# LSTM with a residual over 256 steps: rows two blocks ahead, a second transposed x tile, half the cell state in PSUM

**Trace summary.** How to read it: one execution, slowest core, us unless ns; L and a number is a source line. 1 busy time by engine, 2 the same in 40 slices (tenths; PEclk the granted TensorE clock), 3 DMA queues, 4 the chain that set the end, 5 groups by cost and what they waited for, 6 DMA issues and landing times.

```text
span 518.8 us, 72726 instructions
## 1 busy us (share of the span) xinstructions
PE 478.8 (92%) x33339; PEld 416.4 (80%) x33339; DVE 321.3 (62%) x1732; ACT 358.2 (69%) x2694; POOL 77.0 (15%) x284
## 2 busy tenths in 40 slices
PE   8699698999999999999999999898999989999992
PEld 7578687887878788887878878787887878788882
DVE  1356476666667666665766666576766667576762
ACT  1457477776767777776777777676777767677772
POOL 5001011111111111111111111111111111111110
PEclk9879799999999999999999999999999999999997
DMA  5000000000000000000000000000000000000000
GB/s 188 8 12 14 8 7 14 5 12 7 9 11 6 15 6 12 8 10 10 7 13 5 13 8 10 10 8 13 5 13 7 10 10 6 12 1 9 2 8 11
DMA packets 41933, 7.06 MB, mean 14 GB/s; under 512 B 41069, under 2 KB 41373, under 8 KB 41885
## 3 DMA queue, kind: packets, MB, share of 16 engines
q1 hardware_dynamic: 41416, 5.03, 6.2%
q10 hardware_dynamic: 468, 1.61, 0.9%
HBM read 4.50 MB, written 2.10 MB: 13 GB/s over the span
## 4 chain that ended last, share of the span: by engine, by line
PE 79%; DMA 6%; ACT 4%; DVE 4%; issue 3%; SPq 3%; ACTq 0%; POOL 0%; DVEq 0%
PE gates_ps L418 60%; PE proj_ps L451 18%; DMA rows<-in_x_dram 5%; SPq L172 2%; ACT tanh_c L272 1%; DVE xT L324 1%; DMA wx<-in_L_cond_Wx_dram 1%; DVE h L352 1%; SPq L176 1%; ACT scan L264 1%; DVE states L344 1%; PE gates_ps L482 1%; ACT o_gate L268 1%; ACT f_gate L260 1%; ACT hist L252 1%
## 5 line engine op out<-in xcount | busy, mean ns | idle before, releaser
L418 PEld LDWEIGHTS gates_ps<-h,wh 128*32 128x32 f32 x32768 | 327.3, 110 | 60.5 <-DVE h L352 53.0
L418 PE MATMUL gates_ps<-h,wh 128*32 128x32 f32 (+1 forms) x32768 | 356.4, 193 | 11.0 <-issue 4.3
L260 ACT ACTIVATE f_gate<-gates_ps 128x8 f32<-128x8 f32 x512 | 90.4, 177 | 101.7 <-PE gates_ps L418 101.7
L340 DVE TENSOR_TENSOR scan<-f_gate,states 128x8 f32<-128x8 f32 x512 | 82.1, 160 | 98.8 <-ACT f_gate L260 98.8
L451 PE MATMUL proj_ps<-xT,wx_piece 128*128 128x128 f32 x512 | 126.9, 330 | 16.9 <-POOL signal L223 16.9
L220 POOL COPY wx_piece<-wx 128x128 f32<-128x128 f32 x256 | 69.6, 298 | 408.5 <-DVE xproj L317 400.0
L344 DVE TENSOR_TENSOR_SCAN states<-scan 128x24 f32<-128x24 f32 x512 | 108.4, 212 | 27.1 <-ACT scan L264 1.2
L272 ACT ACTIVATE tanh_c<-states 128x8 f32<-128x8 f32 x512 | 108.8, 213 | 20.5 <-DVE states L344 19.1
L352 DVE TENSOR_TENSOR h<-o_gate,tanh_c 128x8 f32<-128x8 f32 x512 | 85.9, 168 | 31.1 <-ACT tanh_c L272 3.2
L264 ACT ACTIVATE scan<-gates_ps 128x16 f32<-128x16 f32 x512 | 98.7, 193 | 3.7
L451 PEld LDWEIGHTS proj_ps<-xT,wx_piece 128*128 128x128 f32 x512 | 77.3, 190 | 28.7 <-POOL signal L223 18.4
(11 more groups left out here) (43 smaller groups left out, 33.1 us busy)
## 6 DMA issues: line engine op xcount, KB each, us to landing
rows<-in_x_dram SPq DMA_DIRECT2D x240, 8.0 KB, 1.6
out_dram<-rows SPq DMA_DIRECT2D x240, 8.0 KB
wx<-in_L_cond_Wx_dram ACTq DMA_DIRECT2D x2, 512.0 KB, 6.7
wh<-in_L_cond_Wh_dram SPq DMA_DIRECT2D x1, 512.0 KB, 6.1
wh<-in_L_cond_Wh_dram ACTq DMA_DIRECT2D x1, 512.0 KB, 8.8
rows<-in_x_dram SPq DMA_DIRECT2D x16, 2.0 KB
out_dram<-rows SPq DMA_DIRECT2D x16, 2.0 KB
rows<-in_x_dram SPq DMA_DIRECT2D x16, 6.0 KB
```

What stands on the lines that cost most here:

```text
L260: nc.scalar.activation(f_gate[:, c:c + 1, :], preact(t, 2 * c, 1), ACT.Sigmoid).then_inc(f_ready[c], 1)
L340: nc.vector.tensor_tensor(scan_add(c)[:, 2, :], f_gate[:, c, :], c_of(c), ALU.mult).then_inc(scan_ready[c], 1)
L418: last = nc.tensor.matmul(gates_ps[U * a:U * (a + 1), bank, at:at + N * (z1 - z0)], wh[:, c, col:col + U], h[:, c, z0:z1, :].rearrange("p ...
```

**Timings so far.**

| what | value |
|---|---|
| time, median of 3 runs | 519.14 us (518.79 to 519.52) |
| the profiled execution's own time | 520.61 us |
| its span in the trace | 518.8 us |
| PE busy, matmuls | 478.8 us, 92% |
| ACT busy | 358.2 us, 69% |
| DVE busy | 321.3 us, 62% |
| POOL busy | 77.0 us, 15% |
| mean granted PE clock | 0.976 of full |
| chain of waits, by engine | PE 79%, DMA 6%, ACT 4%, DVE 4%, issue 3%, SP issuing 3% |

**Task.**

```python
# x: (8, 256, 256), h0 = cond: (8, 256), Wx, Wh: (256, 1024), b: (1024,)
xW = einsum('ntd,dk->ntk', x, Wx) + b;  c = 0
for t in range(256):
    a = xW[:, t] + h @ Wh
    i, f, o = sigmoid(a[:, :H]), sigmoid(a[:, H:2*H]), sigmoid(a[:, 2*H:3*H])
    g = tanh(a[:, 3*H:])
    c = f * c + i * g
    h = o * tanh(c)
    out[:, t] = x[:, t] + h
```

**Patch.** Row loads are issued two per step in the first half of a block, so that they are all out by step 8, and the loads of blocks 1 and 2 move to second halves. `turn_x` moves from the last step of a block to step 12 and writes `xT_next`; GpSimd copies `xT_next` to `xT` at the start of the next block. GpSimd now waits in each step for the second half of h before it copies weights, and its go signal in even steps is a memset that waits for the copied projection. The cell state of c = 1 lies in PSUM. The last four steps' h are transposed by TensorE, added to x by one VectorE operation, and stored by two transfers, one by SyncE and one by ScalarE. At the start the first load of `wh` waits for the first half of `wx`, VectorE takes five of the eight first projections (it took four), and one warm-up matmul is left out.

```diff
+        xT_next = sb("xT_next", [P, NQ, NC, U])
         hist = sb("hist", [P, NQ, NC, EACH, BLOCK])
+        hist_last = sb("hist_last", [P, NC, N, REST])
+        y_last = sb("y_last", [N * REST, D])
...
+        def states_of(c):
+            return (states[:, :], turn_ps[:, 512 - 3 * N:512])[c]
+
         def c_of(c):
-            return states[:, c, :].rearrange("p (n e) -> p e n", e=3)[:, 2, :]
+            return states_of(c).rearrange("p (n e) -> p e n", e=3)[:, 2, :]
...
-        BY_DVE, BY_ACT = FIRST_ORDER[0:NC * 2], FIRST_ORDER[NC * 2:NM]
+        BY_DVE, BY_ACT = FIRST_ORDER[0:5], FIRST_ORDER[5:NM]
...
+            sp.wait_ge(wx_loaded[0], 16)
             sp.dma_start(wh[:, 0, :], Wh[0:P, :]).then_inc(wh_loaded, 16)
...
-                    for blk in (1, 2, 3) if k == 0 else (k + 3,):
-                        if blk <= NBLK:
-                            load_rows(blk, s)
+                    if s < BLOCK // 2 and k + 3 <= NBLK:
+                        for i in range(2):
+                            load_rows(k + 3, 2 * s + i)
+                    if s >= BLOCK // 2 and k < 2:
+                        for i in range(2):
+                            load_rows(k + 1, 2 * s - BLOCK + i)
                     if s >= BLOCK // 2:
                         sp.wait_ge(rows_ready, k + 1)
                         for i in range(2):
                             store_rows(k, 2 * s - BLOCK + i)
-            sp.wait_ge(rows_ready, NBLK + 1)
-            for i in range(PARTS):
-                store_rows(NBLK, i)
-            sp.wait_ge(rows_stored, 16 * PARTS * (NBLK + 1))
+                    if s == 0 and k == NBLK - 1:
+                        sp.dma_start(y_last[:, :], x[:, T - REST:T, :]).then_inc(last_loaded, 16)
+            sp.wait_ge(last_ready, 1)
+            sp.dma_start(out[0:N // 2, T - REST:T, :], y_last[0:N // 2 * REST, :]).then_inc(rows_stored, 16)
+            sp.wait_ge(rows_stored, 16 * (PARTS * NBLK + 2))
...
-                if t % NC == 0:
-                    pool.wait_ge(xproj_ready, BLOCK + t)
+                pool.wait_ge(h_ready[1], t + 1)
+                if t % BLOCK == 0 and 0 < t < T - BLOCK:
+                    pool.wait_ge(piece_done, NM + t)
+                    pool.wait_ge(xT_set, t // BLOCK + 1)
+                    nc.gpsimd.tensor_copy(xT[:, :, :, :], xT_next[:, :, :, :]).then_inc(xT_moved, 1)
                 m, c = divmod(t % (NM * NC), NC)
                 copied = nc.gpsimd.tensor_copy(wx_piece[t % BODY][:, :], wx[:, c, P * m:P * (m + 1)])
-                if t % BLOCK == 0:
-                    pool.wait_ge(xT_set, min(t // BLOCK + 1, NBLK - 1))
-                    nc.gpsimd.memset(signal[:, t // BLOCK:t // BLOCK + 1], 0.0).then_inc(piece_go, 1)
+                if t % NC == 0:
+
+                    pool.wait_ge(xproj_ready, BLOCK + t)
+                    if t == 0:
+                        pool.wait_ge(xT_set, 1)
+                    nc.gpsimd.memset(signal[:, t:t + 1], 0.0).then_inc(piece_go, 1)
                 else:
                     copied.then_inc(piece_go, 1)
...
-                at = (BODY * group - LEAD) % BLOCK
-                if at == 0:
-                    act.wait_ge(h_turned, (BODY * group - LEAD) // BLOCK + 1)
+                blk, at = divmod(BODY * group - LEAD, BLOCK)
+                if at == 0 and blk < NBLK - 1:
+                    act.wait_ge(h_turned, blk + 1)
                 for c in range(NC):
-                    last = nc.scalar.copy(hist[:, :, c, :, at:at + BODY],
-                                          h[:, c, :, :].rearrange("p t (q e) -> p q e t", q=NQ))
+                    if blk < NBLK - 1:
+                        last = nc.scalar.copy(hist[:, :, c, :, at:at + BODY],
+                                              h[:, c, :, :].rearrange("p t (q e) -> p q e t", q=NQ))
+                    else:
+                        last = nc.scalar.copy(hist_last[:, c, :, at:at + BODY], h[:, c, :, :].rearrange("p t n -> p n t"))
...
+            act.wait_ge(last_ready, 1)
+            act.dma_start(out[N // 2:N, T - REST:T, :], y_last[N // 2 * REST:N * REST, :]).then_inc(rows_stored, 16)
...
+                if blk > 3:
+                    dve.wait_ge(xT_moved, blk - 3)
+                nc.vector.transpose(squares(xT_next[:, :, :, :]), squares(rows[:, blk, :, :, :])).then_inc(xT_set, 1)
...
-                    nc.vector.tensor_tensor_scan(states[:, c, :], scan[:, c, 0, :], scan[:, c, 1, :], 0.0, ALU.mult, ALU.add
+                    nc.vector.tensor_tensor_scan(states_of(c), scan[:, c, 0, :], scan[:, c, 1, :], 0.0, ALU.mult, ALU.add
...
-                    if s == BLOCK - 1 and k + 3 <= NBLK:
+                    if s == BLOCK - 4 and k + 3 <= NBLK:
                         turn_x(k + 3)
                     if s == 4:
                         turn_h(k)
                     if s == 6:
                         add_h(k)
-            turn_h(NBLK)
-            add_h(NBLK)
+            dve.wait_ge(last_loaded, 16)
+            dve.wait_ge(last_turned, 1)
+            nc.vector.tensor_tensor(y_last[:, :], turn_ps[0:N * REST, 0:D], y_last[:, :], ALU.add).then_inc(last_ready, 1)
...
-            warm_up(3)
+            warm_up(2)
...
+            pe.wait_ge(hist_ready, T // BODY)
+            for c in range(NC):
+                last = nc.tensor.transpose(turn_ps[0:N * REST, P * c:P * (c + 1)],
+                                           hist_last[:, c, :, :].rearrange("p n t -> p (n t)"), ident[:, :])
+            last.then_inc(last_turned, 1)
```

More of the change, by code:

```diff
@@ L30, in lstm_residual_kernel @@
     NQ = N // EACH
+    REST = (T - LEAD) % BLOCK
     BANKS = 6
@@ L73, in lstm_residual_kernel @@
         xT = sb("xT", [P, NQ, NC, U])
+        xT_next = sb("xT_next", [P, NQ, NC, U])
         hist = sb("hist", [P, NQ, NC, EACH, BLOCK])
+        hist_last = sb("hist_last", [P, NC, N, REST])
+        y_last = sb("y_last", [N * REST, D])
         h_rows = sb("h_rows", [P, NQ, NC, U])
-        signal = sb("signal", [1, NBLK])
+        signal = sb("signal", [1, T])
         xproj_first = sb("xproj_first", [P, FIRST, STEP])
@@ L83, in lstm_residual_kernel @@
         scan = sb("scan", [P, NC, 2, 3 * N])
-        states = sb("states", [P, NC, 3 * N])
+        states = sb("states", [P, 3 * N])
         tanh_c = sb("tanh_c", [P, NC, N])
@@ L126, in lstm_residual_kernel @@
         rows_loaded = [sem(f"rows_loaded{i}") for i in range(4)]
+        last_loaded = sem("last_loaded")
         rows_stored = sem("rows_stored")
+        last_turned = sem("last_turned")
+        last_ready = sem("last_ready")
         edges_set = sem("edges_set")
@@ L137, in lstm_residual_kernel @@
         xT_set = sem("xT_set")
+        xT_moved = sem("xT_moved")
         piece_go = sem("piece_go")
@@ L215, in _ @@
             for t in range(T):
+                pool.wait_ge(h_ready[1], t + 1)
[3 more added lines that the diff above has]
+                    nc.gpsimd.tensor_copy(xT[:, :, :, :], xT_next[:, :, :, :]).then_inc(xT_moved, 1)
+                m, c = divmod(t % (NM * NC), NC)
+                copied = nc.gpsimd.tensor_copy(wx_piece[t % BODY][:, :], wx[:, c, P * m:P * (m + 1)])
                 if t % NC == 0:
                     pool.wait_ge(xproj_ready, BLOCK + t)
-                m, c = divmod(t % (NM * NC), NC)
-                copied = nc.gpsimd.tensor_copy(wx_piece[t % BODY][:, :], wx[:, c, P * m:P * (m + 1)])
-                if t % BLOCK == 0:
-                    pool.wait_ge(xT_set, min(t // BLOCK + 1, NBLK - 1))
-                    nc.gpsimd.memset(signal[:, t // BLOCK:t // BLOCK + 1], 0.0).then_inc(piece_go, 1)
+                    if t == 0:
+                        pool.wait_ge(xT_set, 1)
+                    nc.gpsimd.memset(signal[:, t:t + 1], 0.0).then_inc(piece_go, 1)
                 else:
@@ L275, in _ @@
             act.wait_ge(zeros_set, 1)
-            nc.scalar.activation(o_gate[:, :, :], states[:, :, 0:N], ACT.Sigmoid)
+            nc.scalar.activation(o_gate[:, 0, :], states[:, 0:N], ACT.Sigmoid)
             act.wait_ge(bias_set, 2)
@@ L323, in turn_x @@
                 dve.wait_ge(rows_loaded[blk % 4], 16 * PARTS * (blk // 4 + 1))
-                nc.vector.transpose(squares(xT[:, :, :, :]), squares(rows[:, blk, :, :, :])).then_inc(xT_set, 1)
+                if blk > 3:
+                    dve.wait_ge(xT_moved, blk - 3)
+                nc.vector.transpose(squares(xT_next[:, :, :, :]), squares(rows[:, blk, :, :, :])).then_inc(xT_set, 1)
             def turn_h(blk):
-                dve.wait_ge(hist_ready, BLOCK // BODY * blk + 1 if blk < NBLK else T // BODY)
+                dve.wait_ge(hist_ready, BLOCK // BODY * blk + 1)
                 nc.vector.transpose(squares(h_rows[:, :, :, :]), hist[:, :, :, :, :].rearrange("p q c e t -> p (q c e t)")
@@ L360, in step @@
                 hidden(1)
-            nc.vector.memset(states[:, :, :], 0.0).then_inc(zeros_set, 1)
+            nc.vector.memset(states[:, :], 0.0).then_inc(zeros_set, 1)
```

(3 more changed lines are left out.)

**Predicted.** Inside a block TensorE and the recurrence together were taken to bound the kernel, at block ends the late row loads. 519.1 - 20 + 1 - 5.5 = 494.6 us; with a little from fewer GpSimd collisions 494, range 488 to 501.

**After the run.** The edit saved 5.8% of the run time.

The changed kernel took 488.69 us (median of 4 runs, 488.52 to 489.64) against 518.96 us, a ratio of 0.9424 with a 95% interval of 0.9402 to 0.9447. That is 30.3 us less.

The account below looks back on a forecast made before the run.

Parts of the forecast that it names:

- the main cause: At the block ends: VectorE's wait for the last row loads goes, 13 ends at 1.2 us and the first at 4.1, 20 us.
- GpSimd's added copy: At the start of a block: the copy to xT takes about 0.6 us, ending just before the projection; 1 us taken back.
- The steps: Steps inside a block, 1.81 us each: a little gained from fewer GpSimd collisions, taking the sum from 494.6 to 494 us.
- The end: Behind the last step: TensorE transposes, one add and two stores end near 513.3 instead of 518.8, saving 5.5 us.
- The start: Before the first steps: neutral, weights only reordered; a TensorE wait for x rows may eat what an earlier wx gives.
- The rival, state in PSUM slowing VectorE: VectorE's scan and product through PSUM: 0.11 us longer per step, 28 us over 256 steps, 522 us; chance of slower 0.03.

**Why the prediction was right.**

I forecast 494 us, 25 us less than before; measured were 488.69, 30.3 us less. The direction, the range of 488 to 501 and the main cause were right; the gain was put too low by 5 us, and the time lies only 0.7 us above the lower bound.

- **The main cause is the late row loads.** I put their removal at 20 us: 13 block ends at 1.2 us and the first at 4.1. With the loads moved alone, the kernel before went from 516.4 to 497.4 us, so they are 19.0 of the 30 us. In the kernel before, the last of a block's 16 loads went out when the projection of its last step was done (the projection is the piece of input projection with which each step ends); VectorE's transpose of x waited for that load, and behind it came GpSimd's go signal and TensorE's next projection. With the loads early a block of 16 steps fell from 30.17 to 28.90 us. I had not counted that the first end cost some 1.6 us beyond its wait: two steps behind it ran at TensorE's lower clock, which the early loads also ended.
- **GpSimd's added copy: I took back 1 us; it costs nothing.** I estimated 0.6 us for copying xT and an end 1.3 us into the step, just before the projection is due. The copy took 0.40 us, the signal was out 0.94 us into the step and the projection started at 1.30. That slack depends on the new place: with GpSimd waiting for the copied projection again, the copy fell on VectorE's product (about 0.25 us instead of 0.17), and the two steps around a block end took 1.85 and 1.84 us instead of 1.79.
- **The steps: this is the term that was mis-sized most.** I put it at "a little", 0.6 us; it was 3.8. That is by how much the blocks behind the first are shorter in the trace of the changed kernel than in that of the kernel with the loads alone moved: 28.67 us a block against 28.90 in the median, of which 0.13 lie in the 14 steps inside a block and 0.10 at its end. My 1.81 us a step held for every second step before; the others took 1.79, and after the change all do, which is TensorE's own 1.37 for the gates and 0.42 for the projection. I had read that TensorE and the way through ScalarE and VectorE to h end together, but counted no gain from pulling h some 20 ns ahead. Two parts of the change do that: GpSimd's copies no longer meet the first scan (0.21 us instead of 0.23), and the state of the second half lies in PSUM, where ScalarE's tanh reads it in 178 ns instead of 213. Each alone is nearly enough: inside a block, 14 steps took 25.08 us with both, 25.10 and 25.16 with one, and 25.25 with neither. What the tanh alone does was not tested, for VectorE's scan and product use the same state. The 0.10 at the block end, where the transpose of x no longer stands in the way of the step's own VectorE work, were not tested alone either.
- **The end: right mechanism, 1.4 us too much.** I forecast 5.5 us, and the traces give 4.1: from the last h to the end of the span 9.4 us before, 5.3 after. Sixteen stores of 6 KB issued one after the other by SyncE set it, about 0.4 us each; with early loads and the old end it was 9.4 us again, and the kernel took 493.2 us against 488.2. My error was the landing: the last 6 KB store of before ended 1.4 us after its issue, and I used that for two stores of 48 KB, which needed 3.1.
- **The start: called neutral, and the traces show no gain for certain.** TensorE had to wait 0.8 us for the x rows, as feared. The first projection began at 17.24 us against 17.90 before, but a kernel with the old start and only the loads moved had it at 16.86, and the changed kernel itself at 16.48 in a second trace.
- **The rival, state in PSUM slowing VectorE, did not come.** The scan into PSUM took 217 ns against 207, the product from PSUM 140 against about 150, and ScalarE's tanh got 35 ns faster. The Trainium skill, "Perfetto Trace Analysis", section "Optimizing Scalar/DVE Operations", gives ScalarE a cheaper access to PSUM than to SBUF (about 51 and 93 ns) and VectorE a dearer one (about 125 and 60 ns). The trace agrees on ScalarE; on VectorE it shows nothing near 65 ns, and the measurement decides.

Loads 19.0, steps 3.8 and end 4.1 make 26.9 of the 30.3 us. The rest is not assigned: the kernel before had a median of 516.4 us beside the one with the loads moved and 519.0 beside the changed kernel, and first blocks differ by up to 2.7 us between kernels with early loads, with the time that the clock spends at its lower level there.

**What to carry to other kernels.**

When the chain of waits shows one engine nearly alone but a transfer at regular distances, measure the period with and without that transfer: the surplus times the count is what an earlier issue is worth. Here it cost nothing, since the kernel before already had a place for every block's rows. When two paths end a step within some 20 ns of each other, a small delay on the other engine is worth something until the floor of the busiest engine is reached, and two remedies for it don't add up. Before you place a copy for a later step, look at what the engine beside it does at that time: here GpSimd's copy, released by h, stayed clear of VectorE's product, and released by the copied projection it fell on it.

**What the runs showed of the hardware.**

A long stall costs more than itself. The windows of TensorE in the kernel before, around the first block end (busy us, granted clock, share and GB/s of the transfers):

```profile
51.00:54.00 3.00, 2.96 (x254) 1.00 0.10 15
54.00:58.00 4.00, 0.25 (x28) 0.91 0.09 15
58.00:64.00 6.00, 5.74 (x262) 0.50 0.02 3
```

TensorE stood nearly still from 54 to 58 us, and from 58 to 64 the granted clock was 0.50, the 1.2 GHz level of the two; the two whole steps in that stretch took about 2.6 us instead of 1.8, 1.6 us more together. The stalls of about 1.1 us at the later block ends had no such effect: the clock is 1.00 from 100 to 480 us. With the loads moved alone it is 1.00 from 40 us on, so this cost went with the loads. Every trace also has a stretch at 0.50 in its first five steps, from 6.8 to 13.7 us long; in the changed kernel it began at 24.4 us, after steps in which TensorE had stood idle for 1.2 and 1.9 us. The Trainium skill, "TensorE: Matmul & The Clock Gate", section "HAM oscillation — how this bites in real kernels", says that a wait for data can put TensorE back to its lower clock; the trace agrees for the wait of 4 us and shows it did not happen at 1.1.

VectorE's product with two SBUF inputs took 0.28 us instead of 0.17 beside GpSimd's copy from SBUF. The Trainium skill, "SBUF — State Buffer", section "Who interferes with whom", says that such a pair contends for a shared port; the row agrees.
